# Drain of the last two batches: order of the early block table, of the first expert weights, of the ranking and of the last batch's steps

## The edit

The early table is cut in two: the part that gives each block's expert moves on VectorE ahead of the steps x2:6 and st2:6, and the part that gives each block's first row (`early_rows`) comes after mk2:7. The W1 copies of blocks 0 and 1 (`W1b`) move from VectorE to ScalarE, in two new steps, weights0 and weights1. The ranking of batch 6 (ra and rs) lies, as before, between gt0:7 and gt1:7, but the end of it (rd:6, rc:6) moves behind the fill of the first blocks. TensorE transposes blocks 0 and 1 before ps:6, after 8 dummy matmuls (`warm(8)`), and starts block 0 after it. The steps of batch 7 that follow are dealt over blocks 0 to 6 in place of 0 to 4.

```diff
 # ScalarE
+            def weights(j):
+                act.wait_ge(s["tab_e"], 1)
+                at = act.value_load(Tab[0:1, 1, j:j + 1], min_val=0, max_val=E - 1)
+                nc.scalar.copy(W1b[j][:], W1[:, bass.ds(at, 1), :, :].rearrange("p o a n -> p (o a) n")).then_inc(s["w1_b"], 1)
...
-                "ek:7 rm:6 vg1:7 eq:7 sg0:7 ot0:6 ot1:6 kev:7 qb:7 sg1:7 vg2:7 sg2:7 sg3:7 r2:6 h2t:6 vg3:7 "
-                "be0:6 be1:6 sq0:7 sq1:7 sex:6 fill_a rm:7 fill_b 0 ot0:7 ot1:7 1 r2:7 2 3 h2t:7 be0:7 be1:7 "
-                "sex:7 4 5-15"), early,
+                "ek:7 rm:6 vg1:7 eq:7 sg0:7 ot0:6 ot1:6 kev:7 qb:7 sg1:7 vg2:7 sg2:7 sg3:7 r2:6 weights0 h2t:6 "
+                "vg3:7 weights1 be0:6 be1:6 sq0:7 sq1:7 fill_a sex:6 rm:7 fill_b 0 1 ot0:7 ot1:7 2 r2:7 3 4 "
+                "h2t:7 5 be0:7 be1:7 sex:7 6-15"), early,
 # VectorE
                 dve.wait_ge(s["w_lo"], E)
+                dve.wait_ge(s["table0"], 1)
...
                 v.tensor_copy(Tab[:, 1, 0:EB], BlE[:, 0, :]).then_inc(s["tab_e"], 1)
+
+            def early_rows():
+
+                f = NbE[:, 1, :]
+                over = lambda a: a.rearrange("p (o e) -> p o e", o=1).to_broadcast([P, EB, E])
                 link(v.tensor_tensor(LeE[:, 1, :, :], LeE[:, 0, :, :], over(f), ALU.mult))
...
             def a(j, r, turn):
-                wait(dve, "h_ps", j * HB - HB)
-                at = dve.value_load(Tab[0:1, 1, j:j + 1] if isinstance(j, int) else Tab[0:1, 1, bass.ds(j, 1)],
-                                    min_val=0, max_val=E - 1)
-                v.tensor_copy(W1b[r % 2][:], W1[:, bass.ds(at, 1), :, :].rearrange("p o a n -> p (o a) n")).then_inc(s["w1_b"], 1)
+                if not isinstance(j, int) or j >= 2:
+                    wait(dve, "h_ps", j * HB - HB)
+                    at = dve.value_load(Tab[0:1, 1, j:j + 1] if isinstance(j, int) else Tab[0:1, 1, bass.ds(j, 1)],
+                                        min_val=0, max_val=E - 1)
+                    v.tensor_copy(W1b[r % 2][:], W1[:, bass.ds(at, 1), :, :].rearrange("p o a n -> p (o a) n")).then_inc(s["w1_b"], 1)
...
-                "qe:7 qs:7 kt:7 x2:6 st2:6 mk0:7 sta:7 mk1:7 table n2:6 stb:7 wob:7 mk2:7 mk3:7 gt0:7 ra:6 rs:6 "
-                "gt1:7 ms:7 rd:6 rc:6 fill on:7 0 took 1 x2:7 st2:7 2 n2:7 3 ra:7 rs:7 4 rc:7 rd:7 5 table2 6 "
-                "table3 7 table4 8-15"), early,
+                "qe:7 qs:7 kt:7 table x2:6 st2:6 mk0:7 sta:7 mk1:7 n2:6 stb:7 wob:7 mk2:7 table1 mk3:7 gt0:7 "
+                "ra:6 rs:6 gt1:7 ms:7 fill rd:6 0 on:7 rc:6 1 took 2 x2:7 st2:7 3 n2:7 4 5 ra:7 rs:7 6 rc:7 rd:7 "
+                "7 table2 8 table3 9 table4 10-15"), early,
 # TensorE (after the waits of "fill")
+                    warm(8)
+                    a(0, 0, 0)
+                    a(1, 1, 0)
+                elif word == "first":
+                    b(0, 0, 0)
+                else:
+                    early_blocks(word)
...
-                "sc3:7 lb0:6 S2:7 lb1:6 p2:7 S3:7 p3:7 ps:6 fill 0 to0:7 to1:7 1 pr:7 2 3 th2:7 lb0:7 lb1:7 4 "
-                "ps:7 5-15"), early,
+                "sc3:7 lb0:6 S2:7 lb1:6 p2:7 S3:7 p3:7 fill ps:6 first 0 1 to0:7 to1:7 2 pr:7 3 4 th2:7 5 lb0:7 "
+                "lb1:7 6 ps:7 7-15"), early,
```

More of the change, by code:

```diff
@@ L684, in _ @@
             step, early_blocks = block_pipeline(a, b, c)
+            def weights(j):
+                act.wait_ge(s["tab_e"], 1)
+                at = act.value_load(Tab[0:1, 1, j:j + 1], min_val=0, max_val=E - 1)
+                nc.scalar.copy(W1b[j][:], W1[:, bass.ds(at, 1), :, :].rearrange("p o a n -> p (o a) n")).then_inc(s["w1_b"], 1)
             def early(word):
-                if word == "fill_a":
+                if word in ("weights0", "weights1"):
+                    weights(int(word[-1]))
+                elif word == "fill_a":
                     a(0, 0, 0)
@@ L1062, in early @@
                     early_table()
+                elif word == "table1":
+                    early_rows()
                 elif word == "took":
@@ L1348, in early @@
                     pe.wait_ge(s["s_tmp"], 2 * B)
-                early_blocks(word)
+                    warm(8)
[5 more added lines that the diff above has]
+                    early_blocks(word)
             pipeline(pe, (
```

## The computation

```python
mod = (_silu(L0_c) @ L0_wmod).reshape(8, 6, 1, -1)
sa, ca, ga, sb, cb, gb = ...            # shifts, scales and gates of each batch
h = _layernorm(x) * (1 + ca) + sa
x = x + ga * attn(h)                    # 4 heads; S = exp(g) S + k v ; o = q S ; rms norm; silu gate; Wo
h = _layernorm(x) * (1 + cb) + sb
# ffn(h): 8 experts, each token goes to its top 2
probs = softmax(h @ router_w.T); topk_vals, topk_idx = top_k(probs, 2)
for eid in range(8):
    w = sum(where(topk_idx == eid, topk_vals, 0))
    out += w[:, None] * (gelu(h @ w1[eid].T) @ w2[eid].T)     # hidden size 512
x = x + gb * out
```

## Where the time went without the edit

| | |
|---|---|
| time, median of 3 runs | 371.35 us (369.83 to 372.0) |
| the profiled execution's own time, and its span | 371.2 us, 369.1 us |
| TensorE matmul busy | 323.9 us (88% of the span) |
| VectorE, ScalarE, GpSimd busy | 250.6, 247.2, 175.3 us |
| the chain that ended last, by engine | TensorE 56%, VectorE 23%, issue 9%, ScalarE 4%, GpSimd 4% |
| one indirect DMA of GpSimd to the expert output | 1.09 us, x78 (62 of them from YS) |

### One profiled run, no edit

How to read it: one execution, slowest core, us unless ns; L and a number is a source line. 1 busy time by engine, 2 the same in 40 slices (tenths; PEclk the granted TensorE clock), 3 DMA queues, 4 the chain that set the end, 5 groups by cost and what they waited for, 6 DMA issues and landing times.

```text
span 369.1 us, 8472 instructions
## 1 busy us (share of the span) xinstructions
PE 323.9 (88%) x2310; PEld 281.9 (76%) x2311; DVE 250.6 (68%) x816; ACT 247.2 (67%) x563; POOL 175.3 (47%) x212
## 2 busy tenths in 40 slices
PE   7878998998998979989788498899999999999920
PEld 7357694885957849679377498799999999999920
DVE  2568899999999898777975735585333434445962
ACT  5795987987879879696663366855655655655610
POOL 5000000714507145072360486387888887776870
PEclk9889999999999999999998699999999999999975
DMA  6693000100101001010012132124443233227744
GB/s 169 195 415 138 0 2 1 45 15 18 43 2 40 21 14 46 0 38 22 8 52 58 25 96 65 38 70 131 124 134 93 77 89 93 61 67 240 238 116 142
DMA packets 27574, 29.91 MB, mean 81 GB/s; under 512 B 4309, under 2 KB 22144, under 8 KB 27280
## 3 DMA queue, kind: packets, MB, share of 16 engines
q1 hardware_dynamic: 22992, 20.98, 19.0%
q0 software_dynamic: 4544, 8.47, 7.0%
HBM read 17.67 MB, written 12.68 MB: 82 GB/s over the span
## 4 chain that ended last, share of the span: by engine, by line
PE 56%; DVE 23%; issue 9%; ACT 4%; POOL 4%; DMA 2%; DVEq 1%; POOLq 0%; ACTq 0%; SPq 0%
PE ps L1334 15%; PE ps L1202 5%; PE ps L1320 5%; PE ps L1322 4%; PE ps L1321 4%; PE ps L1260 4%; POOL expert_out L470 3%; PE ps L1175 2%; DVE O L889 2%; PE ps L1236 2%; PE ps L1251 2%; DVE Ms L884 2%; DVE PT L854 2%; PE ps L1210 2%; DVE Cum L787 2%
## 5 line engine op out<-in xcount | busy, mean ns | idle before, releaser
L459 POOL DMA_INDIRECT expert_rows<-HR,SlotI x64 | 72.9, 1139 | 21.2 <-issue 20.6
L470 POOL DMA_INDIRECT expert_out<-YS,Ids x62 | 67.3, 1086 | 19.1 <-issue 17.7
L1334 PE MATMUL ps<-W,G 128*128 x624 | 75.9, 275 | 0.0
L447 POOL TENSOR_TENSOR PadP<-IdRw 128x1 f32<-128x1 f32 x47 | 12.7, 269 | 128.3 <-DVE HR L936 119.2
L1334 PEld LDWEIGHTS ps<-W,G 128*128 128x128 f32 x624 | 73.0, 192 | 0.0
L664 ACT ACTIVATE G<-ps 128x512 f32<-128x512 f32 x78 | 46.5, 598 | 9.9 <-PE ps L1322 4.5
L1320 PE MATMUL ps<-XThi,W1b 128*128 128x256 f32 x156 | 47.9, 307 | 5.8 <-DVE XTlo L1056 3.7
L1050 DVE CAST W1b<-W 128x1024 fp32r x39 | 27.2, 697 | 34.3 <-PE ps L1322 29.3
L1322 PE MATMUL ps<-XThi,W1b 128*128 128x256 f32 x156 | 44.5, 285 | 0.0
L1321 PE MATMUL ps<-XTlo,W1b 128*128 128x256 f32 x156 | 44.4, 285 | 0.0
L681 ACT ACTIVATE YS<-ps,Ids 128x128 f32<-128x128 f32 x62 | 19.4, 365 | 34.8 <-PE ps L1334 34.8
(11 more groups left out here) (195 smaller groups left out, 641.9 us busy)
## 6 DMA issues: line engine op xcount, KB each, us to landing
XR<-expert_rows SPq DMA_DIRECT2D x39, 130.0 KB
Y<-expert_out SPq DMA_DIRECT2D x8, 512.0 KB, 5.4
W<-in_w1T SPq DMA_DIRECT2D x1, 2048.0 KB, 10.2
W<-in_w2T SPq DMA_DIRECT2D x1, 2048.0 KB, 14.7
out<-X SPq DMA_DIRECT2D x8, 256.0 KB
expert_rows<-PadRow SPq DMA_DIRECT2D x9, 130.0 KB
Gate<-gate_rows SPq DMA_DIRECT2D x1, 1024.0 KB, 4.6
expert_rows<-HR,SlotI POOLq DMA_INDIRECT x64
```

What stands on the lines that cost most here:

```text
L459: nc.gpsimd.indirect_dma_start(rows_dram, bass.IndirectOffsetOnAxis(ap=SlotI[u][:, k, c:c + 1], axis=0), HR[u][:, k, c, :], None, bounds_c ...
L470: nc.gpsimd.indirect_dma_start(y_dram, bass.IndirectOffsetOnAxis(ap=Ids[to][:, half, 0:1], axis=0), YS[to][:, half, :], None, bounds_check ...
L1334: ins = mm(bank_y(j, r)[:, half * D:(half + 1) * D], G[r % 2][:, k, t], w2, start=(k == 0), stop=(k == KH - 1))
```

## Forecast, written ahead of the run

The prediction took TensorE's waits as the bound, with only its idle time in the drain to be won: 2.9 + 3 + 1 + 2.3 + 1 = 10.2 us, against 1 us allowed for GpSimd, gave 362 us, range 358 to 367.

## Measured

The kernel now needs 2.7% less time.

The changed kernel takes 361.58 us (median of 4 runs, 361.29 to 361.93), the kernel before 371.68 us in the same comparison (369.83 to 373.41): a ratio of 0.9726, 95% interval 0.9688 to 0.9763. A second comparison gave 362.97 us beside 371.93 us, a ratio of 0.9757, interval 0.9709 to 0.9805. So the change is worth 9 to 10 us by the medians. The profiled execution has a span of 359.5 us, as against 369.1 us.

What follows compares the result with a forecast made beforehand.

Steps and rivals of the forecast that it cites:

- The table: At batch 6's norm in the drain: moving part of the early table ends TensorE's 2.92 us wait for H2, about 2.9 us.
- Block 0: At block 0's first matmul: rd:6, rc:6 and a weight copy leave XTlo's way on VectorE, 3 us of 3.67 back.
- The 1 us for the transposes: Around block 0, where TensorE idles 5.31 of 8.60 us: earlier transposes may win another 1 us.
- The clock: Around block 0's start, TensorE's clock at 0.79 and 0.50 of full speed: less idling should give about 1 us.
- The new deal of batch 7's steps: Between 222 and 238 us: more blocks in between hide perhaps 2.3 of TensorE's 3.07 us idle behind queued gelus.
- GpSimd's backlog: GpSimd, close to full between 262 and 300 us: backlog grows by one or two blocks, 1 us allowed at the end.
- The slower outcome of 376 us: Block loads wait for the table's second part and GpSimd's backlog stays: 5 us more than is won; slower given 0.04.
- The bound: TensorE's waits bind where the change acts; outside the drain it never idles, 38.00 of 38 us between 262 and 300 us.

## Looking back

### Why the prediction of 362 us was right, and which of its steps were not

**The main cause.** TensorE is the bound, and in the drain it stood still behind VectorE: 2.92 us for the normed batch 6 (H2), 1.64 us for the ranking's counts and 3.67 us for block 0's low part (XTlo). The second of these waits, in the kernel before:

```profile
204.23 0.36 PE L1290 MATMUL ps<-Count,Ones 128*128 128x8 f32 x2 [1.64 <-DVE Count L922]
```

The first and the third went but for 0.25 us, the second is filled with other work, and with the waits went two dips of TensorE's clock, one behind the wait for H2 and one at block 0. Measured from batch 6's X add to the end, so that the start of the execution is left out, the kernel before takes 182.40 us. With the early table split and moved alone it takes 178.16 us, with the ranking's end, the first weights and the early transposes moved as well 174.80 us, and with the new deal of batch 7's steps, which makes the changed kernel, 174.68 us: 4.24 + 3.36 + 0.12 = 7.72 us. The 0.12 us lie within the 0.2 us by which two profiles of one kernel differ. Undone one at a time in the changed kernel, the table costs 4.92 us (367.99 us in all) and the ranking's end with the weights 4.73 us (367.36 us). These two add up to more than the whole, so the parts are not independent. The second is not quite the part of 3.36 us undone, as it keeps the early transposes and the 8 dummy matmuls ahead of block 0, with which block 0 comes at 18.64 us behind the X add, where without them it came at 17.91 us.

**The table: right, and larger than said.** The prediction had 2.9 us, from TensorE's wait of 2.92 us for H2 and from VectorE's idle 1.73 us ahead of the X add, which would take in the table's first part. H2's transposes came 2.96 us sooner behind the X add, with 0 us of wait. Behind the old wait TensorE's clock was 0.70 of full speed (2.4 GHz is full, 1.2 GHz the lower level) over 5.60 us, and without it it is 1.00; that gives 1.6 us more up to block 0's first matmul, measured with the table alone changed.

**Block 0: the wait right, the sum too large.** The prediction had 3 us from rd:6, rc:6 (the end of batch 6's ranking) and the weight copies leaving VectorE's list ahead of XTlo, and 1 us more from the earlier transposes. With the table already moved, block 0's first matmul comes at 15.06 us behind the X add in place of 17.91, 2.85 us sooner and not 4, and the end 3.36 us sooner. The wait for XTlo fell from 3.67 to 0.25 us (0.68 us in a second profile). With the ranking's end and the weights alone put back it was 3.43 us again, so this part does not come without them, and the dummy matmuls and early transposes alone bring nothing. What these moves would give without the early transposes was not tried. The 1 us for the transposes is not there: the waits ahead of block 0 fell from 1.64 + 3.68 us to 0.21 us (for a row load) + 0.25 us, 4.86 us less, but 2.02 us of that are filled by the 8 dummy matmuls, which the prediction did not count:

```profile
196.15 2.02 PE L1129 MATMUL ps<-IdRw 128*128 128x128 f32 x16
```

(Each dummy matmul stands in the trace as two.)
As block 0 still waits a little for VectorE, it might come no sooner without them; that was not tried.

**The clock: too small.** The prediction had 1 us, for the low clock around block 0. The stretch of 3.10 us behind block 0's start ran at 0.50 before and runs at 1.00 now, which is 0.50 * 3.10 = 1.6 us. The dip behind H2, another 1.6 us, stood in no term. Of these 3.2 us a part is lost again, as the net of the stretch from block 0 to the end is only 0.29 us (159.91 to 159.62 us): TensorE's waits behind block 0 add up to 0.28 + 1.29 + 0.79 + 0.35 + 1.06 = 3.77 us, where they were 3.07 us, and 0.2 us go at the end. The remaining 0.4 us were not followed.

**The new deal of batch 7's steps: wrong.** The prediction had 2.3 of the 3.07 us that TensorE idled between 222 and 238 us; the measured worth is 0.12 us. Those 3.07 us are 1.29 us and 0.74 us of waiting for a gelu and 1.04 us for H2T, batch 7's transposed norm, so they were not all behind gelus, as the prediction read them. The step that failed is that more blocks in between would hide the gelu waits. With the new deal they are 1.29 and 0.79 us, with the old one put back 1.29 and 0.73 us. ScalarE takes its list in order: between the gelus of two blocks stands the batch's norm, which waits 1.92 us for VectorE's statistics, and then the switch back to the gelu table. The timeline of ScalarE in the changed kernel:

```profile
217.15 0.30 ACT L517 ACTIVATE LnV<-MV,EpsC 128x4 f32<-128x4 f32 x1 [1.92 <-DVE MV L763]
217.48 0.21 ACT L519 ACTIVATE Rstd<-LnV 128x4 f32<-128x4 f32 x1
217.59 0.36 ACT L671 CAST XThi<-ps 128x256 fp32r<-128x256 f32 x1
...
217.96 1.28 ACT L488 ACT_TABLE_LOAD   x1
...
219.26 1.09 ACT L664 ACTIVATE G<-ps 128x512 f32<-128x512 f32 x2
```

The new deal keeps x2:7, st2:7 and r2:7 in one gap between two blocks, so the same chain stands in the way, and TensorE waits 1.29 us in both kernels. That this chain is the cause is read from the trace; a list with these steps in different gaps was not tried. From the end of the cast at 217.95 us to the gelu at 219.26 us the switch takes 1.31 us, 1.28 us of it the load. The Trainium skill (ScalarE: Activation LUTs, What ACT_TABLE_LOAD costs) has about 1283 ns for the load, which the trace's 1.28 us bears out, and 2.66 us for a whole switch with its drain, where the 1.31 us of this trace decide.

What the deal did win, the 1.04 us for H2T, it gave back. It moves the late table's steps two blocks back on VectorE, among those that free the row buffers (Ids), and behind them the load of block 15 and the eight stores of pad rows stand in the load queue ahead of block 16's load. The pad stores begin at 245.48 us, 2.0 us after block 12's transposes (243.48 us), where they began at 254.83 us, 0.57 us ahead of the same block's (255.40 us). So TensorE waits 1.06 us for block 16's rows. With the old deal in the otherwise changed kernel the pad stores begin 0.56 us ahead of block 12's transposes (245.77 and 246.33 us), and that wait is gone. That the late table's place alone does it is read from the traces; it was not tried by itself.

**GpSimd's backlog: 0.2 us in place of 1 us.** The prediction allowed 1 us for it at the end. ScalarE's scalings of the blocks' rows, with the start of the first and of the last, before and after:

```profile
L681 ACT ACTIVATE YS<-ps,Ids x62: 359/368/380, 215.9 to 353.6; 128x128 f32<-128x128 f32 x62
```

```profile
L681 ACT ACTIVATE YS<-ps,Ids x62: 358/368/382, 205.6 to 343.8; 128x128 f32<-128x128 f32 x62
```

From the last one to the end it is 369.1 - 353.6 = 15.5 us before and 359.5 - 343.8 = 15.7 us after. The slower outcome of 376 us, by late row loads and this backlog, did not come either: TensorE waits 0.21 us for rows ahead of block 0 and 1.06 us at block 16.

**The bound: true where it was read.** The prediction said that TensorE never idles outside the drain. That holds from 262 to 300 us, the stretch it was read from, but between 60 and 120 us TensorE was busy 55.64 of 60 us, in both kernels. The change touches nothing there, so the sum does not suffer.

**The start: not foreseen.** Of the 9.6 us between the two profiled spans 1.88 us were there before the drain began, in code that the change does not touch. A second profile of the changed kernel, with the X add at 186.85 us in place of 184.82 us, shows that this is chance. What the traces show of the change is 7.7 us, where the prediction's terms make 9.2 us (10.2 less the 1 for the backlog). So that 362 us was met within 0.5 us is luck: the table and the clock gave more than predicted, block 0's part less, the deal almost nothing, and the first comparison had the early start in its favour. The medians say 9.0 and 10.1 us. The kernel before had spans of 367.8 to 372.4 us over its executions, and the two traced ones have 369.1 and 368.9 us. Where the longest of them lose 3 us was not seen. In one comparison the five with 371.0 to 372.4 us have a mean granted clock of 0.951 to 0.956, the two with 369.5 and 369.6 us one of 0.960 and 0.959, which points at the clock; but in another an execution of 370.9 us has 0.962. It stays open.

### What to carry to other kernels

A wait of the bounding engine costs more than it lasts: here 2.9 us of idle TensorE cost 4.2 to 4.9 us with the slow clock behind it, so remove the waits that a dip follows first. Work that nobody needs yet (the second part of the table, the end of a ranking) belongs in an idle gap of its engine or behind the first producer that the bounding engine waits for, and a copy can go to whichever engine is idle there, even if it takes 1.05 us in place of 0.69 us. Spreading steps over more blocks hid nothing here while the chain that stalls stayed inside one gap, and steps that are moved back can hold up what stands behind them in a list, as the traces have it for the row load of block 16, with 1.06 us.

### What the runs showed of the hardware

The start of one and the same program differs from execution to execution. In the eight profiles, whose programs are the same up to the drain, TensorE's first dummy matmuls (24 in the trace) took 4.45, 4.85 and 5.04 us in three and 5.39 to 5.49 us in five; from 8 to 20 us the granted clock was 0.95 to 1.00 in the three and 0.86 in the five, and batch 6's X add came at 184.8 to 185.6 us in the three and at 186.3 to 186.9 us in the five. The Trainium skill (TensorE: Matmul & The Clock Gate, Part 1) calls the number of matmuls at the lower clock "run-variable", and the cost of the ramp under 1% of a typical span. The difference between the two profiles of the changed kernel, 2.0 of 361.5 us or 0.6%, fits that; what the whole ramp costs was not measured. It is as large as single parts of this change, so two kernels are better compared from a common event behind the start, where the same program repeated within 0.2 us.
